# The last attention head: denominators as 60 rows in single transfers ahead of the weights, and a regrouped output projection

**Profiler page.** One profiled execution on the slowest core, in us unless ns is written; L12 is line 12 of the kernel. 1 busy time (PEld: TensorE's weight loads), 2 busy tenths in 40 slices (PEclk: granted clock), 3 DMA queues, 4 the chain that ended last, 5 costly groups with the idle time before them and its releaser, 6 DMA issues.

```text
span 1399.8 us, 19803 instructions
## 1 busy us (share of the span) xinstructions
PE 1361.5 (97%) x7388; PEld 909.5 (65%) x7388; DVE 891.6 (64%) x1367; ACT 701.3 (50%) x1279; POOL 805.7 (58%) x260
## 2 busy tenths in 40 slices
PE   9999999999989999999999999999999997888999
PEld 7778888888855555555655555565555544766787
DVE  5334434343478888787878888787878614766572
ACT  4222222222247667666767666676667683332320
POOL 4000000000029999999999999999999983511351
PEclk9999999999999999999999999999999998989999
DMA  6486666757467988898889889888988674310030
GB/s 235 156 256 198 195 207 187 218 179 222 147 177 181 219 190 203 190 222 186 205 194 219 199 196 213 195 202 196 218 190 198 132 166 142 123 51 1 31 121 30
DMA packets 112063, 244.59 MB, mean 175 GB/s; under 512 B 18757, under 2 KB 51825, under 8 KB 96622
## 3 DMA queue, kind: packets, MB, share of 16 engines
q1 hardware_dynamic: 100750, 161.72, 38.6%
q0 software_dynamic: 11232, 81.79, 29.2%
HBM read 101.34 MB, written 53.63 MB: 111 GB/s over the span
## 4 chain that ended last, share of the span: by engine, by line
PE 64%; DVE 3%; DMA 2%; ACT 1%; SPq 1%; issue 0%; POOL 0%; DVEq 0%; POOLq 0%
PE bank L767 18%; PE bank L780 16%; PE bank L752 16%; PE bank L1356 6%; PE bank L1235 1%; PE bank L803 1%; PE bank L1294 1%; PE bank L807 1%; PE bank L852 1%; DVE o_part L1548 1%; PE bank L1307 1%; DMA dma_sum<-denominators 1%; PE bank L1316 0%; PE bank L1311 0%; ACT keys L1394 0%
## 5 line engine op out<-in xcount | busy, mean ns | idle before, releaser
L982 POOL TENSOR_TENSOR pool_sum<-prob,pool_sum 128x2048 f32<-128x2048 f32 x141 | 675.0, 4787 | 400.7 <-PE bank L780 391.8
L898 DVE TENSOR_REDUCE parts<-bank 128x1 f32<-128x512 f32 x952 | 580.4, 680 | 130.6 <-PE bank L752 129.0
L1018 ACT ACTIVATE prob<-bank 128x512 f32<-128x512 f32 x896 | 455.2, 614 | 159.3 <-PE bank L767 159.3
L767 PE MATMUL bank<-qs,keys 97*128 97x512 f32 x1024 | 414.7, 412 | 3.6 <-PEq L89 2.4
L752 PE MATMUL bank<-keys,qs 96*128 96x512 f32 x952 | 378.8, 398 | 0.0
L767 PEld LDWEIGHTS bank<-qs,keys 97*128 97x128 f32 x1024 | 192.9, 189 | 155.7 <-issue 93.2
L780 PE MATMUL bank<-prob,vh 128*32 128x512 f32 x1792 | 214.0, 602 | 0.7 <-ACT prob L1018 0.7
L752 PEld LDWEIGHTS bank<-keys,qs 96*128 96x128 f32 x952 | 181.2, 190 | 38.2 <-issue 4.9
L248 ACT ACTIVATE khi<-bank,bk_sb 128x512 fp32r<-128x512 f32 x64 | 43.8, 690 | 215.8 <-PE bank L400 214.3
L315 DVE SCALAR_TENSOR_TENSOR klo<-bank,bk_sb,khi 128x512 fp32r<-128x512 f32 x64 | 47.7, 750 | 116.6 <-ACT khi L248 116.6
L780 PEld LDWEIGHTS bank<-prob,vh 128*32 128x32 f32 x1792 | 48.5, 109 | 107.8 <-issue 82.1
(11 more groups left out here) (210 smaller groups left out, 1280.6 us busy)
## 6 DMA issues: line engine op xcount, KB each, us to landing
dma_sum<-prob POOLq DMA_DIRECT2D x78, 1024.0 KB, 9.5
keys<-keys_high SPq DMA_DIRECT2D x112, 256.0 KB, 4.7
keys_high<-khi SPq DMA_DIRECT2D x16, 1024.0 KB, 4.4
keys_low<-klo SPq DMA_DIRECT2D x16, 1024.0 KB, 7.8
values<-o_part SPq DMA_DIRECT2D x16, 1024.0 KB, 8.7
vh<-values SPq DMA_DIRECT2D x32, 512.0 KB, 7.5
o_part<-in_ctxT SPq DMA_DIRECT2D x15, 1024.0 KB, 10.9
keys<-keys_low SPq DMA_DIRECT2D x56, 256.0 KB, 4.5
```

Of the source, the lines that this page charges most:

```text
L767: pe.matmul(score_bank(h, k)[:, :], keys[0:KM, u, k * P:(k + 1) * P], qs[0:KM, h % 3, :], start=True, stop=True).then_inc(score_ready, 1)
L898: dve.tensor_reduce(parts[:, n % C, n // C:n // C + 1], pass1[n % UNIT_BANKS][:, :], AX.X, ALU.max).then_inc(part_done, 1)
L982: pool.tensor_tensor(total, four(h, q), total, ALU.add).then_inc(pool_added, 1)
L1018: act.activation(one(h, k), score_bank(h, k)[:, :], ACT.Exp, scale=1.0 / math.sqrt(HD)).then_inc(exp_done, 1)
```

**Starting point.**

- median of 3 runs: 1403.11 us (1402.13 to 1403.17)
- the profiled execution's own time: 1401.73 us
- its span: 1399.8 us
- TensorE busy: 1361.5 us (97%)
- VectorE busy: 891.6 us (64%)
- ScalarE busy: 701.3 us (50%)
- GpSimd busy: 805.7 us (58%)
- mean granted TensorE clock: 0.985

**Task.**

```python
def _L0_xattn_ref(query, key, value, Wq, bq, Wk, bk, Wv, bv, Wo, bo):
    q = query @ Wq + bq
    k = key @ Wk + bk
    v = value @ Wv + bv
    ...  # 16 heads of 32
    scores = jnp.einsum('bhqd,bhkd->bhqk', q, k) / jnp.sqrt(jnp.asarray(HEAD_DIM, q.dtype))
    attn = jax.nn.softmax(scores, axis=-1)
    out = jnp.einsum('bhqk,bhkd->bhqd', attn, v)
    out = out.transpose(0, 2, 1, 3).reshape(B, S, D_MODEL)
    return out @ Wo + bo
...
x = x + _L0_xattn_ref(_layernorm(x, axis=-1), ctx_1024, ctx_1024, ...)
x = x + _L0_attn_ref(_layernorm(x, axis=-1), ...)
x = x + _L0_ffn_ref(_layernorm(x, axis=-1), ...)
```

**Change tried.** Denominators are loaded by one transfer of 60 rows (head and token tile) instead of four of 15 rows, ahead of the output weights' loads instead of behind the first two; the inverses are stored by one transfer instead of four, and spread by four instead of 15. The memset of the denominators' tile is gone, and VectorE inverts them before it splits the first weights. Output sums of groups 0, 1 and 2 stand after tiles 49, 57 and 61 of the last head (before: groups 0 and 1 after 45 and 61, group 2 behind the head); the high parts of groups 0 and 1 stand inside the head, the high parts of weights at other tiles. Chunk 3 and head 15 are projected tile by tile.

```diff
-OUT_SUMS = {45: 0, 61: 1}
-SPLIT_AT = {47: 0, 48: 1, 56: 2, 59: 3}
+OUT_SUMS = {49: 0, 57: 1, 61: 2}
+SPLIT_AT = {51: 0, 53: 1, 62: 2}
+HIGH_AT = {60: 0, 63: 1}
...
+        ROWS = LAST * C
...
-            sp.wait_ge(den_done, LAST)
-            load_wo(0)
-            load_wo(1)
             store_den(LAST - 1)
             sp.wait_ge(den_stored[0], 8 * H)
             sp.wait_ge(den_stored[1], 8 * H - 16)
-            sp.wait_ge(den_set, 1)
-            for t in range(C):
-                sp.dma_start(den4[t * HD:t * HD + LAST, :, :], den_d[:, 0:LAST, tokens(t)].rearrange("j h n -> h j n")).then_inc(den_in, 16)
-            load_wo(2)
-            load_wo(3)
+            sp.dma_start(den4[0:ROWS, :, :], den_d.rearrange("j h (t n) -> (h t) j n", t=C)[0:ROWS, :, :]).then_inc(den_in, 16)
+            load_wo(0)
+            load_wo(1)
             sp.wait_ge(inv_ready, 1)
-            for t in range(C):
-                sp.dma_start(inv_d[0:LAST, tokens(t)], den_inv[t * HD:t * HD + LAST, :]).then_inc(inv_stored, 16)
-            sp.wait_ge(inv_stored, 16 * C)
-            for h in range(LAST):
-                l = h % 4
-                sp.dma_start(spread[l * HD:(l + 1) * HD, h // 4, :], inv_d[h:h + 1, :].to_broadcast([HD, S])).then_inc(spread_in[h // 4], 16)
-            load_wo(4)
+            sp.dma_start(inv_d.rearrange("h (t n) -> (h t) n", t=C)[0:ROWS, :], den_inv[0:ROWS, :]).then_inc(inv_stored, 16)
+            sp.wait_ge(inv_stored, 16)
+            for g in range(C):
+                m = 4 if g < C - 1 else 3
+                sp.dma_start(spread[0:m * HD, g, :], inv_d[4 * g:4 * g + m, :].unsqueeze(1).to_broadcast([m, HD, S])).then_inc(spread_in[g], 16)
+            for c in range(2, C + 1):
+                load_wo(c)
...
             values(LAST, TAIL)
-            out_sums(2)
             last_denominators()
             out_sums(3)
-            for c in range(C):
-                out_projection(c)
-                if c == 1:
+            for c in range(C - 1):
+                pe.wait_ge(wo_lo, c + 1)
+                pe.wait_ge(att_lo, c + 1)
+                for t in range(C):
+                    out_projection(c, t)
+                if c == 0:
                     last_out_sum()
-            last_head_projection()
+            pe.wait_ge(row_zero, 1)
+            pe.wait_ge(wo_lo, C + 1)
+            pe.wait_ge(att_lo, C + 1)
+            for t in range(C):
+                out_projection(C - 1, t)
+                last_head_projection(t)
...
-            dve.memset(den4, 1.0).then_inc(den_set, 1)
             dve.memset(a_lo[KW - 1:KW, C - 1, :].bitcast(F32), 0.0).then_inc(row_zero, 1)
+            dve.wait_ge(den_in, 16)
+            link(dve.tensor_reduce(den_sum[0:ROWS, :], den4[0:ROWS].rearrange("p j n -> p n j"), AX.X, ALU.add))
+            dve.reciprocal(den_inv[0:ROWS, :], den_sum[0:ROWS, :]).then_inc(inv_ready, 1)
             weights_low(0)
             weights_low(1)
-            dve.wait_ge(den_in, 16 * C)
-            link(dve.tensor_reduce(den_sum, den4.rearrange("p j n -> p n j"), AX.X, ALU.add))
-            dve.reciprocal(den_inv, den_sum).then_inc(inv_ready, 1)
-            weights_low(2)
-            weights_low(3)
...
             divided(0)
             divided(1)
             low_part(0)
+            weights_low(2)
+            divided(2)
+            low_part(1)
+            weights_low(3)
+            low_part(2)
             weights_low(4)
-            low_part(1)
-            for g in (2, 3):
-                divided(g)
-                low_part(g)
+            divided(3)
+            low_part(3)
...
                     if h == LAST and k in SPLIT_AT:
                         weights_high(SPLIT_AT[k])
-            high_part(0)
+                    if h == LAST and k in HIGH_AT:
+                        high_part(HIGH_AT[k])
+            weights_high(3)
+            high_part(2)
             weights_high(4)
-            high_part(1)
             values_out(LAST)
-            high_part(2)
             high_part(3)
```

More of the change, by code:

```diff
@@ L577, in attend @@
         den_in, inv_stored, spread_in = sem("den_in"), sem("inv_stored"), [sem(f"spread_in{g}") for g in range(C)]
-        wo_hi, wo_lo, den_set, inv_ready = sem("wo_hi"), sem("wo_lo"), sem("den_set"), sem("inv_ready")
+        wo_hi, wo_lo, inv_ready = sem("wo_hi"), sem("wo_lo"), sem("inv_ready")
         row_zero = sem("row_zero")
@@ L841, in _, with out_projection, last_head_projection @@
             TERMS = ((0, 0), (0, 1), (1, 0))
-            def out_projection(c):
+            def out_projection(c, t):
                 r = slice(0, P if c < C - 1 else KW)
[L846 to L858, removed]
-                for n, (i, j) in enumerate(TERMS):
[L860 to L864, removed]
+                for n, (i, j) in enumerate(TERMS):
+                    pe.matmul(acc[t][:, :], (a_hi, a_lo)[i][r, c, tokens(t)], (w_hi, w_lo)[j][r, c, :],
+                              start=c == 0 and n == 0, stop=False)
+            def last_head_projection(t):
+                r = slice(t * HD, (t + 1) * HD)
+                for n, (i, j) in enumerate(TERMS):
+                    m = pe.matmul(acc[t][:, :], (a15_hi, a15_lo)[i][r, :], (w15_hi, w15_lo)[j][r, :], start=False, stop=n == 2)
+                m.then_inc(w_done, 1)
             for h in range(H):
@@ L921, in _ @@
             dve.wait_ge(den_done, LAST)
-            dve.memset(den4, 1.0).then_inc(den_set, 1)
             dve.memset(a_lo[KW - 1:KW, C - 1, :].bitcast(F32), 0.0).then_inc(row_zero, 1)
+            dve.wait_ge(den_in, 16)
+            link(dve.tensor_reduce(den_sum[0:ROWS, :], den4[0:ROWS].rearrange("p j n -> p n j"), AX.X, ALU.add))
+            dve.reciprocal(den_inv[0:ROWS, :], den_sum[0:ROWS, :]).then_inc(inv_ready, 1)
             weights_low(0)
             weights_low(1)
-            dve.wait_ge(den_in, 16 * C)
-            link(dve.tensor_reduce(den_sum, den4.rearrange("p j n -> p n j"), AX.X, ALU.add))
-            dve.reciprocal(den_inv, den_sum).then_inc(inv_ready, 1)
-            weights_low(2)
-            weights_low(3)
             def divided(g):
                 r = rows_of(g)
-                dve.wait_ge(spread_in[g], 16 * (4 if g < C - 1 else 3))
+                dve.wait_ge(spread_in[g], 16)
                 dve.wait_ge(o_sum, g + 1)
```

**Estimate beforehand.** TensorE was taken to bound the stage, except for its 6.92 us hole. Gains of 4.9, 3.5 and 2.5 us sum to 10.9; less 2 us for waits, this gave 1394.2 us, between 1390.5 and 1399.5.

**Outcome.** The kernel needs nearly the same time, 0.34% more.

| | before | after |
|---|---|---|
| median of 10 runs | 1403.14 us (1401.4 to 1405.38) | 1408.34 us (1404.45 to 1409.14) |
| ratio to before, 95% interval | | 1.0034 [1.0026, 1.0043] |
| the profiled execution, and its span | 1401.73 us, 1399.8 us | 1407.36 us, 1405.6 us |
| TensorE: last sums of the denominators of heads 0 to 14, to the first product of the output projection | 1137.50 to 1177.17: 39.67 us | 1138.60 to 1182.69: 44.09 us |
| from that product to the end of the span | 222.6 us | 222.9 us |

The kernel became about 5 us slower. The last two lines of the table say where: the stage between the denominators and the projection is 4.42 us longer, and what follows differs by 0.3 us. (1.1 us of the two spans' difference lies ahead of the change.)

What follows compares the result with a forecast made beforehand.

Steps and rivals of the forecast that it cites:

- What bounds the stage: Where the change acts, TensorE sets the time except for a 6.92 us hole: group 1's sums wait for group 0's division.
- some 4 us: Group 1's sums stand four tiles and one burst earlier in TensorE's list, so TensorE reaches the wait that much earlier.
- The denominators' load at 4 us: The load took 7.45 us behind two weight loads and beside an accumulating transfer; alone in front it should take 4 us.
- One store of inverses at 0.4 and 3.5 us: Four stores took 4.02 us to issue, the last 4.60 to land; one should need about 0.4 and 3.5.
- Fewer issues for the spread: With these and the shorter way through DRAM, the first group's inverses should be there some 8 us earlier.
- the 4.9 us: Gain from TensorE's hole before group 1's sums shrinking from 6.92 us to a remaining wait of about 2 us.
- A high clock through a short wait, 3.5 us: After a short hole TensorE's clock stays high, so work of 12.70 us at 0.71 takes about 9: 3.5 us gained.
- 2.5 us from projecting tile by tile: Projecting the last chunk by tile starts the first norm about nine matmuls and part of head 15's earlier: 2.5 us.
- The way to slower, 1407 us: First weights, behind the denominators, come late; ScalarE waits, TensorE stops as long and clocks low; slower chance 0.06.
- the 2 us taken off for later weights and small waits: Deduction for waits on later weights and inside the head, since more hangs on ScalarE's and VectorE's order there.

**Why the prediction was wrong.**

It forecast 1394.2 us, faster by 8.9; the kernel took 1408.34 us, slower by 5.2.

**The main cause of the loss.** The inverses, which VectorE needs spread over the 32 rows of each head before it can divide the sums of a group of heads, come in four transfers whose outermost dimension is 4 (in the last, 3). Such a transfer ran on four of the 16 DMA engines: the DMA share was 0.25 while nothing else but the weights behind it ran, against 0.53 with the 15 transfers of 32 rows in the kernel before. In the changed kernel these four engines also had to carry their part of an accumulating transfer of 1 MB. Group 0's division came 9.94 us after the spread's first issue instead of 3.42, and the weights queued behind landed 17.71 us after theirs. With the 15 transfers put back alone the kernel took 1402.0 us (ratio 0.9997 [0.9987, 1.0007]): the whole loss. The whole loss takes both parts: with the four transfers kept, and the accumulating transfer beside them replaced by 16 small products on TensorE, 1401.46 us were measured (0.9991 [0.9976, 1.0006]). The four transfers put alone into the kernel before, where no accumulating transfer runs beside them, cost 2.5 us (1405.61 us, ratio 1.0017 [1.0006, 1.0027]).

**What bounds the stage: right.** TensorE's hole behind the division of group 0, and the low clock after it, were what the change had to remove. TensorE arrived at this wait 3.8 us earlier (the start of group 1's sums less the idle time: 1153.77 instead of 1157.58), as forecast ("some 4 us"). (Counted from the stage's start, which was 1.1 us later, it is 4.9 us.)

**The denominators' load at 4 us: right in kind.** It took 2.17 us in the changed kernel's profile. In the profile of the run with only the old order of chunk 3 and head 15 put back, the accumulating transfer was issued 0.87 us ahead of it instead of 0.4 us behind, and it took 8.76 us. So this gain hangs on which of two queues comes first, and by how much: with that order and the 15 transfers of the spread both put back, the accumulating transfer was 0.03 us ahead and the load took 2.19 us.

**One store of inverses at 0.4 and 3.5 us: mis-sized.** It took 6.29 us in all, the issue 0.35 of them; the four took 7.52. The gain was 1.2 us, not 4.7. Two weight loads stood ahead of the store in its queue in both kernels, and an accumulating transfer ran beside it in both. In the profile with only the old order of chunk 3 and head 15 put back no weights were under way any more, all packets from 1155 to 1159 were those of the accumulating transfer, and the store still took 5.26 us. So the accumulating transfer can hold it alone; no run took that away.

**"Fewer issues for the spread", and group 0 there some 8 us earlier: the step that failed.** The prediction counted issues and took the spread's landing as unchanged. From the first issue of the denominators' load to the division of group 0 it took 20.50 us instead of 21.85: the load gained 6.6 us and the store 1.2, and the spread gave back 6.5. Group 0 came at 1162.56 instead of 1163.76. Since TensorE arrived 3.8 us earlier, the wait became 9.53 us, not 2, and the 4.9 us never came. (The prediction's own figures, 6.92 us of wait, sums 4 us earlier and inverses 8 us earlier, leave 2.9 us and not 2.)

**A high clock through a short wait, 3.5 us: not put to the test.** The wait did not become short, so the granted clock fell in it as before (0.63 from 1157 to 1160, 0.50, the 1.2 GHz level, from 1160 to 1163), and the 3.5 us did not come. The shortest first hole of any run, 4.26 us without the accumulating transfer, had 0.51 from 1157 to 1160. A hole of 1.46 us ahead of the last burst of values, with the 15 transfers and the old order of chunk 3 and head 15 put back, left it at 1.00, and the burst took 1.92 us; behind a hole of 2.93 us in the changed kernel it took 3.60.

**2.5 us from projecting tile by tile: wrong in its end.** The first norm did start 1.85 us after chunk 3's first product (1191.57 to 1193.42) instead of 3.90 (1186.09 to 1189.99). But head 15's products, side by side over four tiles, took 0.97 us for twelve; three of one tile took 0.96 us at the high clock and 1.64 at the low one, and the first tile's transposes stood behind all four tiles: 18.43 us after the projection's first product instead of 15.72. With the old order put back alone the kernel took 1406.29 us instead of 1408.34, which their intervals do not separate; with the 15 transfers back as well, 1401.18 against 1402.0. So no gain shows, and the cost, if there is one, is about 2 us at most.

**The way to slower, 1407 us: near in time, in part by luck.** It had ScalarE wait for the first weights. It waited 0.62 us for them. The third piece, queued behind the spread, made it wait 1.37 us, and TensorE had a hole of 2.93 us there, against 1.46 with the 15 transfers put back; the 2 us taken off for later weights and small waits covered a part of that. The larger loss lay in the wait for the spread.

**Where the expected gain went.** With the spread's shape and the order of chunk 3 and head 15 both put back, the rest of the change brought 0.1% (1401.18 us, ratio 0.999 [0.9981, 0.9999]): the store took 6.3 us where 3.9 were forecast, and the faster load was given back in a spread that now ran beside the accumulating transfer (8.46 us for group 0 even in 15 transfers, 1152.30 to 1160.76), so that a hole of 7.87 us was left. Without that transfer as well, the hole was 4.43 us and 1401.05 us were measured; there VectorE's two weight splits beside GpSimd's sums took 6.65 us and held the division. That they are the next limit is read from the trace and not tested. The stage was then 2.7 us shorter in the profile than with the transfer (36.63 against 39.31 us), but it began 1.95 us later (1140.41 and 1138.46); the medians of the two kernels (1401.05 and 1401.18 us) hardly differ. Why it began later stays open.

**What to carry to other kernels.**

Before merging small transfers into one, look at its outermost dimension: a broadcast with 4 in front took a quarter of the DMA engines, and fewer issues did not pay for it. A transfer that is moved forward also meets other traffic; list what is in its queue and on the same engines at the new time, and size its landing from a row with the same neighbours. And when the next work on TensorE stands behind the last tile anyway, finishing the first tile early is no gain by itself: here the tile-by-tile order brought TensorE's next work 2.7 us later, since the products of one tile did not run side by side.

**What was not expected of the hardware.**

- The DMA share of the spread was 0.25 in four transfers and 0.53 in fifteen of the same bytes. Its neighbour suffered too: from 1159 to 1163 the share was 0.26 for the spread and the accumulating transfer together, as if the latter had work left on those four engines only.
- The same load of denominators took 2.17 us when it was issued 0.4 us ahead of the accumulating transfer, and 8.76 us when it was issued 0.87 us behind it.
- VectorE's subtraction of two tiles in SBUF took 0.69 us, and 5.64 us (at 1153.12 in the changed kernel) while GpSimd added tiles. The Trainium skill, "SBUF — State Buffer", section "Who interferes with whom", says that a VectorE operation with two SBUF inputs contends with a GpSimd one that reads SBUF, and that the order of issue decides which of them blocks. The durations agree with the first part. The second doesn't show here: the subtraction began 0.28 us ahead of GpSimd's sum (1153.12 and 1153.40, though GpSimd's times in the profile are rough) and yet was the one that took long.
